# Last slots in a new order, expert rows turned in front of the down product, and places read one expert ahead

**Trace summary.** One profiled execution on the slowest core, in us unless ns is written; L12 is line 12 of the kernel. 1 busy time (PEld: TensorE's weight loads), 2 busy tenths in 40 slices (PEclk: granted clock), 3 DMA queues, 4 the chain that ended last, 5 costly groups with the idle time before them and its releaser, 6 DMA issues.

```text
span 1057.7 us, 10906 instructions
## 1 busy us (share of the span) xinstructions
PE 866.6 (82%) x3053; PEld 429.0 (41%) x3053; DVE 729.1 (69%) x1317; ACT 561.4 (53%) x885; POOL 734.4 (69%) x636
## 2 busy tenths in 40 slices
PE   4389998998999899999999996686643897989750
PEld 2034443433444343444444442244321465666530
DVE  3679998898888889888989898475552432222216
ACT  5358876775767577768787885553311121222110
POOL 3899988997999877898989896436626015545550
PEclk9689999998999899999999998786666787888775
DMA  7835444644636535535353440211211013232317
GB/s 222 237 91 141 121 115 126 168 115 114 180 103 159 148 102 135 150 80 143 96 136 104 113 126 1 59 41 61 80 53 51 23 31 101 81 94 79 101 35 238
DMA packets 89673, 115.19 MB, mean 109 GB/s; under 512 B 12960, under 2 KB 47238, under 8 KB 89614
## 3 DMA queue, kind: packets, MB, share of 16 engines
q1 hardware_dynamic: 80672, 102.87, 35.7%
q0 software_dynamic: 4608, 9.51, 2.7%
q10 hardware_dynamic: 4334, 2.13, 0.7%
HBM read 22.02 MB, written 21.14 MB: 41 GB/s over the span
## 4 chain that ended last, share of the span: by engine, by line
PE 56%; issue 14%; DVE 10%; DMA 5%; POOL 5%; SPq 3%; ACT 3%; another core or an unknown queue 3%; DVEq 0%; POOLq 0%; ACTq 0%
PE ps L1149 7%; PE ps L642 6%; PE ps L1075 6%; PE ps L1170 4%; PE ps L1130 4%; PE ps L1136 4%; DVE wnum L1526 3%; PE ps L1102 3%; PE ps L1116 3%; PE ps L1110 2%; POOL kv L951 2%; PE ps L1100 2%; PE ps L1127 2%; DMA kv<-expert_in_scratch 2%
## 5 line engine op out<-in xcount | busy, mean ns | idle before, releaser
L951 POOL TENSOR_TENSOR kv<-kv,kT 128x1024 f32<-128x1024 f32 x128 | 306.3, 2394 | 63.4 <-DMA kv<-vT 46.6
L1520 DVE TENSOR_TENSOR_SCAN kvsum<-kv,ps 128x256 f32<-128x256 f32 x256 | 166.9, 673 | 9.9 <-POOL kv L956 9.9
L956 POOL TENSOR_TENSOR kv<-kv 128x512 f32<-128x512 f32 x128 | 165.9, 1307 | 0.0
L633 POOL DMA_INDIRECT pair_out_scratch<-kv,idx_y x80 | 76.8, 960 | 126.3 <-DVE kv L772 103.2
L1526 DVE TENSOR_TENSOR wnum<-kvsum,ps 128x1024 f32<-128x1024 f32 x128 | 154.2, 1204 | 1.0
L1149 PE MATMUL ps<-u,w 128*128 128x512 f32 x256 | 122.3, 600 | 1.5 <-issue 0.9
L1365 ACT ACTIVATE hT<-ps,bias_h 128x512 f32<-128x512 f32 x128 | 84.6, 690 | 36.8 <-PE ps L1149 36.8
L1075 PE MATMUL ps<-u,wqkv 128*128 128x512 f32 x192 | 96.7, 629 | 5.5 <-ACT u L1281 3.3
L1170 PE MATMUL ps<-wnum,gather_e 128*32 128x512 f32 x512 | 69.2, 613 | 14.0 <-DVE wnum L1526 7.5
L619 POOL DMA_INDIRECT expert_in_scratch<-wnum,scat_u x64 | 62.9, 983 | 20.4 <-issue 17.9
L1149 PEld LDWEIGHTS ps<-u,w 128*128 128x128 f32 x256 | 48.7, 192 | 63.9 <-issue 54.7
(11 more groups left out here) (243 smaller groups left out, 1693.9 us busy)
## 6 DMA issues: line engine op xcount, KB each, us to landing
kv<-vT SPq DMA_DIRECT2D x256, 256.0 KB, 4.3
expert_in_scratch<-room SPq DMA_DIRECT2D x16, 325.0 KB, 4.8
kv<-expert_in_scratch SPq DMA_DIRECT2D x16, 325.0 KB, 2.9
pair_out_scratch<-room SPq DMA_DIRECT2D x16, 256.0 KB, 4.5
wnum<-x SPq DMA_DIRECT2D x16, 256.0 KB, 2.8
kv<-pair_out_scratch SPq DMA_DIRECT2D x8, 512.0 KB, 4.3
x<-in_L_attn_x_dram SPq DMA_DIRECT2D x8, 256.0 KB, 4.3
mod<-mod_scratch SPq DMA_DIRECT2D x1, 2048.0 KB, 9.8
```

Source lines behind the costliest of these rows:

```text
L633: pool.indirect_dma_start(out=y_dram, out_offset=bass.IndirectOffsetOnAxis(ap=idx_y[:, par, j:j + 1], axis=0), in_=yes[:, par, j * P:(j + ...
L951: pool.tensor_tensor(pair, pair, kT[:, par:par + 1, :].to_broadcast([P, 2, S]), ALU.mult).then_inc(kv_weighed, 1)
L956: pool.tensor_tensor(even_, even_, odd_, ALU.add).then_inc(kv_done, 1)
L1520: dve.tensor_tensor_scan(kvsum[:, i, 1:PAIRS + 1], kv[:, par, i, 0:PAIRS], ps_q[:, 0:PAIRS], 0.0, ALU.add, ALU.bypass).then_inc(kvsum_done, 1)
```

**Old kernel.**

| | before |
|---|---|
| timed runs | 1045.79, 1048.8, 1053.61 us |
| median | 1048.8 us |
| profiled execution | 1059.5 us, its span 1057.7 us |
| mean granted clock of TensorE | 0.881 of full |
| busy in the span | PE 866.6 us (82%), POOL 734.4 (69%), DVE 729.1 (69%), ACT 561.4 (53%) |
| logits of row 2 done, slot 33 ends | 700.5 us |
| first shared product, first expert turn | 717.5 us, 852.4 us |
| end of the last down product | about 1021 us |

**Reference program.**

```python
mod = (silu(c) @ wmod)                  # per row: sa, ca, ga, sb, cb, gb
h = layernorm(x) * (1 + ca) + sa
for l in range(4):                      # attention net
    q, k, v = h @ Wq + bq, h @ Wk + bk, h @ Wv + bv
    att = causal_linear_attention(elu(q) + 1, elu(k) + 1, v)   # 16 heads of 8
    h = ln(h + att @ Wo + bo)
    h = ln(h + gelu(h @ W1 + b1) @ W2 + b2)                    # 128 -> 512 -> 128
x = x + ga * ln(h, gf, bef)
h = layernorm(x) * (1 + cb) + sb
# mixture of 16 experts (128 -> 176 -> 128), two per token, capacity C = 640
vals, idx = top_k(softmax(h @ router_w + router_b), 2)          # vals normalised
pos = running count of the earlier picks of the same expert     # within = pos < C
expert_inputs[idx, pos] = h                                     # scatter of token rows
expert_outputs = (silu(in @ w_gate) * (in @ w_up)) @ w_down     # per expert
routed = sum over k of expert_outputs[idx, pos] * vals * within
shared = (silu(h @ sw_gate) * (h @ sw_up)) @ sw_down
x = x + gb * (h + shared + routed)
```

**Change tried.**

1. **Drain order.** Slots 33 to 42 get a function of their own, `drain_slot(k)`, on PE, ACT and DVE, with another order of the same calls; some calls of slots 31 and 32 move too. Row 0's "g" root goes from POOL to ACT and its row pass to DVE. Row 1's normalising pass stands at the end of slot 32 on ACT, row 2's between the gelus of slot 33. DVE's gain of row 0 moves from the end of slot 31 to its middle. PE makes the shared product of a row first in its slot, then the down product of the row before, then routes, turns and logits.
2. **Two halves of hid and sil.** They lie in `kT` and `vT` now, `hid` once for even and once for odd rows.
3. **Shared output.** DVE adds the down product to `Hr` in place, one instruction. The gain and the addition to x follow in the expert stage, one row behind each of the experts 0 to 7.
4. **Experts.** PE turns the rows of expert e+1 in front of the down product of e-1.
5. **Places.** POOL copies places and weights of expert e+1 in front of the scatters of expert e (`labels`).

The diff, cut to its core (the old order of the drain is in the functions above):

```diff
         CONSTS_ALL = CONSTS + 11
         DRAIN = STEPS
         F_ROOTS = {DRAIN + 1: (3, 4), DRAIN + 2: (5,), DRAIN + 3: (6,), DRAIN + 4: (7,)}
-        G_ROOTS = {DRAIN + 2: (3, 4), DRAIN + 3: (5,), DRAIN + 4: (6,), DRAIN + 5: (7,)}
+        G_ROOTS = {DRAIN: (0,), DRAIN + 2: (3, 4), DRAIN + 3: (5,), DRAIN + 4: (6,), DRAIN + 5: (7,)}
         MERGED = STEPS - 4
...
         swg = sb("swg", [P, 3 * P])
         swd = sb("swd", [P, 2, D])
-        sil_a, sil_b, hid_a, hid_b = (hT[:, j, :] for j in range(FC))
-        ysh = w2[:, 0, :, :]
...
-            def scatter_outputs(e, par):
+            def labels(e, par):
                 wait(pool, y_scat[par], ((e - par) // 2) * (16 * CT))
                 pool.wait_ge(xe_load[par], ((e - par) // 2 + 1) * 16)
+                wait(pool, q["ye_sb"], e - 1)
                 pool.tensor_copy(idx_y[:, par, :], xes[:, par, :, D]).then_inc(q["idx_ready"], 1)
                 pool.tensor_copy(weight_y[:, par, :], xes[:, par, :, D + 1]).then_inc(q["idx_ready"], 1)
+            def scatter_outputs(e, par):
                 pool.wait_ge(q["idx_ready"], 2 * e + 2)
                 pool.wait_ge(q["ye_sb"], e + 1)
                 for j in range(CT):
                     pool.indirect_dma_start(
                         out=y_dram, out_offset=bass.IndirectOffsetOnAxis(ap=idx_y[:, par, j:j + 1], axis=0),
                         in_=yes[:, par, j * P:(j + 1) * P], in_offset=None).then_inc(y_scat[par], 16)
+            labels(0, 0)
             for e in range(E):
+                if e < E - 1:
+                    labels(e + 1, (e + 1) % 2)
                 scatter_outputs(e, e % 2)
...
             def expert(e, par):
                 hidden(e, par, 0)
+                if e < E - 1:
+                    transposes(e + 1, 1 - par)
                 if e > 0:
                     down(e - 1, 1 - par)
-                if e < E - 1:
-                    transposes(e + 1, 1 - par)
                 hidden(e, par, 1)
...
             dve.wait_ge(q["shd_ps"], b + 1)
-            wait(dve, q["xsh_done"], b)
-            dve.tensor_tensor(ysh[:, :, :], ps[:, 5, :].rearrange("p (n d) -> p n d", d=D), Hr[:, tile_rows(b), :], ALU.add
+            dve.wait_ge(hs_load[b % RING], 32 * (b // RING + 1))
+            dve.wait_ge(q["ht_ps"], b + 1)
+            dve.tensor_tensor(Hr[:, tile_rows(b), :], ps[:, 5, :].rearrange("p (n d) -> p n d", d=D), Hr[:, tile_rows(b), :], ALU.add
                               ).then_inc(q["ysh_step"], 1)
-            dve.wait_ge(q["ysh_step"], 2 * b + 1)
-            dve.tensor_tensor(ysh[:, :, :], ysh[:, :, :], wide(mod[:, b:b + 1, 3, :]), ALU.mult).then_inc(q["ysh_step"], 1)
-            dve.wait_ge(q["ysh_step"], 2 * b + 2)
-            dve.tensor_tensor(X[:, tile_rows(b), :], X[:, tile_rows(b), :], ysh[:, :, :], ALU.add).then_inc(q["xsh_done"], 1)
+        def dve_shared_gain(dve, b):
+            dve.wait_ge(q["ysh_step"], b + 1)
+            dve.tensor_tensor(Hr[:, tile_rows(b), :], Hr[:, tile_rows(b), :], wide(mod[:, b:b + 1, 3, :]), ALU.mult).then_inc(q["ysh_gain"], 1)
+            dve.wait_ge(q["ysh_gain"], b + 1)
+            dve.tensor_tensor(X[:, tile_rows(b), :], X[:, tile_rows(b), :], Hr[:, tile_rows(b), :], ALU.add).then_inc(q["xsh_done"], 1)
...
                     dve.tensor_tensor(ehid_a[:, par, part], esil_a[:, :], ps[:, 2, 0:HC], ALU.mult).then_inc(q["eha_done"], 1)
+                if e < B:
+                    dve_shared_gain(dve, e)
             experts(dve, expert)
...
                     label_empty(k - 4)
                 if k == DRAIN:
                     gain_and_add(pool, 1, "f")
-                    pool_last_root(pool, 0, "g")
                     gain_and_add(pool, 2, "f")
-                    gain_and_add(pool, 0, "g")
                     pool_last_root(pool, 1, "g")
...
-                if k == DRAIN + 1:
-                    pe_turn_rows(pe, 1)
                 if here(C):
...
+            def drain_slot(k):
+                s = k - DRAIN - 1
+                if s == 0:
+                    attention_out(k - 2)
+                    variance1(k - 2)
+                    turn_x(k - 4)
+                    ffn_out_first(k - 3)
+                    pe_route(pe, 0)
+                    ffn_out_rest(k - 3)
+                    ffn_in(k - 2, 0, k)
+                    ffn_in(k - 2, 1, k)
+                    pe.wait_ge(lvar1_done, STEPS)
+                    variance2(k - 3)
+                    ffn_in(k - 2, 2, k)
+                    pe_turn_rows(pe, 1)
+                    ffn_in(k - 2, 3, k)
+                    pe_logits(pe, 1)
                     pe_turn_rows(pe, 2)
-                    pe_logits(pe, 1)
                     pe_logits(pe, 2)
-                if k == DRAIN + 2:
+                if s == 1:
+                    ffn_out_first(k - 3)
+                    ffn_out_rest(k - 3)
+                    turn_x(k - 4)
+                    pe.wait_ge(lvar2_done, STEPS - 1)
+                    variance2(k - 3)
                     pe_turn_rows(pe, 3)
                     pe_route(pe, 1)
                     pe_turn_rows(pe, 4)
                     pe_logits(pe, 3)
                     pe_logits(pe, 4)
-                if k in (DRAIN + 3, DRAIN + 4, DRAIN + 5):
-                    pe_turn_rows(pe, k - DRAIN + 2)
-                    pe_logits(pe, k - DRAIN + 2)
-                if k > DRAIN + 2 and k in ROUTE_SLOT:
-                    pe_route(pe, ROUTE_SLOT.index(k))
-                if 0 <= k - SHARED_SLOT < B:
-                    pe_shared(pe, k - SHARED_SLOT)
-                if 1 <= k - SHARED_SLOT <= B:
-                    pe_shared_down(pe, k - SHARED_SLOT - 1)
-            for k in range(SLOTS):
+                if 0 <= s - 1 < B:
+                    pe_shared(pe, s - 1)
+                if s == 2:
+                    turn_x(k - 4)
+                if 0 <= s - 2 < B:
+                    pe_shared_down(pe, s - 2)
+                if s in (2, 4, 5):
+                    pe_route(pe, s if s == 2 else s - 1)
+                if s in (2, 3, 4):
+                    pe_turn_rows(pe, s + 3)
+                    pe_logits(pe, s + 3)
+            for k in range(DRAIN + 1):
                 slot(k)
+            for k in range(DRAIN + 1, SLOTS):
+                drain_slot(k)
...
+                if k == DRAIN:
+                    act_last_root(act, 0, "g")
+                    keep_x(Er)
                 if k + 2 < B:
...
-                        if k == DRAIN and j in (0, 1):
-                            act_last_normalise(act, j, "g")
-                        if k == DRAIN + 1 and j == 2:
-                            act_turned_rows(act, 1)
                 if here(Er) and LAST_ROW <= Er < MERGED:
...
+                    keep_x(k - 4)
+                if k in ROUTE_SLOT:
+                    act_route(act, ROUTE_SLOT.index(k))
+                if s == 0:
+                    act.preload_act_table_set("gelu_and_others")
+                    keep_y2(k - 3)
+                    gelu(k - 2, 0)
+                    gelu(k - 2, 1)
                     act_last_normalise(act, 2, "g")
-                if k == DRAIN + 1:
+                    gelu(k - 2, 2)
+                    act_turned_rows(act, 1)
+                    gelu(k - 2, 3)
                     act_turned_rows(act, 2)
-                if k == DRAIN + 2:
+                if s == 1:
...
                     newton(Bq)
+                if k == DRAIN - 1:
+                    gain_and_add(dve, 0, "f")
+                if k == DRAIN:
+                    dve_last_row(dve, 0, "g")
+                    dve_last_stats(dve, 1, "g")
+                if here(Bq):
...
                     dve_last_stats(dve, 3, "f")
                     dve_last_stats(dve, 4, "f")
-                if k == DRAIN + 1:
+                    dve_last_stats(dve, 2, "g")
+            def drain_slot(k):
+                s = k - DRAIN - 1
+                if s == 0:
+                    attention(k - 2)
+                    dve_choose(dve, 0)
                     norm2(k - 4)
-                    dve_choose(dve, 0)
                     dve_last_row(dve, 3, "f")
-                    norm1(C)
+                    norm1(k - 2)
                     dve_place(dve, 0)
                     dve_last_stats(dve, 3, "g")
                     dve_last_row(dve, 4, "f")
                     dve_last_stats(dve, 4, "g")
                     dve_last_stats(dve, 5, "f")
-                if k == DRAIN + 2:
+                if s == 1:
                     norm2(k - 4)
+                    dve_choose(dve, 1)
                     dve_last_row(dve, 3, "g")
-                    dve_choose(dve, 1)
                     dve_last_row(dve, 5, "f")
+                    dve_place(dve, 1)
                     dve_last_row(dve, 4, "g")
-                    dve_place(dve, 1)
                     dve_last_stats(dve, 5, "g")
                     dve_last_stats(dve, 6, "f")
-                if k == DRAIN + 3:
+                if s == 2:
```

(23 more changed lines are left out.)

109 lines of the change are left out of this document (58 added, 51 removed).

**Effect.** Change in run time: -5.1%.

The changed kernel takes a median of 996.41 us (994.66 to 1006.46, 4 runs) against 1051.2 for the kernel before (1045.79 to 1059.2, 4 runs): a ratio of 0.949, 95% interval 0.940 to 0.958. The forecast was 996. Medians in this document are of all executions; the ratios and their intervals leave out executions more than 1.5% above the fastest of their kernel.

The account below looks back on a forecast made before the run. Waits bound the drain, and PE work nearly bound the experts. From the profiled 1059.5 us, 60 off in the drain, 15 off in the experts and 11 added for late PE results gave 996; 8-in-10 range 976 to 1032.

Parts of the forecast that it names:

- DVE's gain of row 0: Slot 31: moved to mid slot it takes 1.37 us, and row 30's attention comes 1.5 us earlier.
- Slots 32 and 33: Before the drain: ACT's table load 12.8 us earlier, at 663.4; the 24.3 us behind it stay; slot 33 ends at 687.7.
- The slots to the last scatter: Drain: shared net starts at 708.5 us, place(3) is ready at 754, the last three scatters end at 786.
- The two chains, 792, without a hold: Drain: PE's and POOL's chains meet, first expert turn at 792 instead of 852, 60 us off.
- The hold, +11: Drain: DVE gets finished PE products late, behind POOL's scatters; 11 us added, ends 0 and 30.
- Rival 1: Drain: PE's results are held until the scatters end; 27 of 60 us gained, total 1018 to 1030; chance 0.20.
- Experts, -15: Expert stage: 9.5 us per expert instead of 10.6, 15 us off; ends 0 and 32.
- Shared output, 0: Sixteen DVE instructions moved behind experts 0 to 7 cost 0; with cover gone, 11 us.
- The sum: Whole kernel: 1059.5 - 60 - 15 + 11 = 995.5, so 996 us; 53 us less than the median, 5%.
- Rival 2: Expert stage: PE stays at its lower clock throughout, +64 us, total 1075, slower than before; chance 0.05.
- rival 3: Drain and experts: waits only change names; 9 us and half the expert gain stay, total 1033; chance 0.08.

Follow-up runs that it names:

- e10: The changed kernel, with POOL waiting before each row's scatter until the row before has landed: 975.05 us, 0.929 of the kernel before.
- e6: The changed kernel with two POOL pauses: row 6's scatter waits until DVE has taken down row 4, row 7's until down row 5: 979.13 us, 0.933 of before.
- e3: The changed kernel with places copied early but PE's old expert order, down product in front of the turn: 990.95 us, 0.946 of before.
- e7: The changed kernel with the gain and addition of the shared output back behind each row's down product in the drain: 989.67 us, 0.943 of before.
- e4: The kernel before with both expert edits (turn first, places early) and the old drain: 1031.69 us, 0.984 of before.
- e8: The changed kernel with DVE's gain of row 0 at the end of slot 31 again: 995.63 us, 0.947 of before.
- e5: The changed kernel with only the first of eight indirect DMAs issued for each of rows 5 to 7: 974.89 us, 0.929 of before.
- e12: The kernel before, with POOL waiting before each row's scatter until the row before has landed: 1027.5 us, 0.980 of before.

**Why the prediction was right, step by step.**

**DVE's gain of row 0.** Taken at 1.37 us, measured 1.10; the move worth 1.5, measured 1.8 up to slot 33. Here the measurement is nearer to the Trainium skill (SBUF — State Buffer, "Who interferes with whom") than I had it: 0.4 us over the 0.69 that such an instruction takes elsewhere, about the half microsecond that I had worked out from the rule; the POOL product that ran when it started ended 0.5 us later, at 629.7. At the end of the slot the three other profiles show 1.84, 2.66 and 2.66, that is 1.2 to 2.0 us over it; the 5.15 us of the earlier trace rows were one execution's.

**Slots 32 and 33.** ACT's load that opens slot 33 forecast 12.8 us earlier. From slot 32's load to it was 39.3 us and is 24.2: 15.0. Slot 32's load before:

```profile
636.96 1.28 ACT L1377 ACT_TABLE_LOAD   x1
```

And after, with slot 33's load and the last logits of that slot:

```profile
634.29 1.28 ACT L1407 ACT_TABLE_LOAD   x1
...
658.50 1.28 ACT L1454 ACT_TABLE_LOAD   x1
...
683.60 0.40 PE L497 MATMUL ps<-rw,kv 128*128 128x16 f32 x2
```

The 24.3 us behind it became 25.5, so slot 33 ends at 684.0, forecast 687.7; 2.7 of these 3.7 us lie ahead of slot 32.

**The slots to the last scatter.** The shared net began at 706.1 (forecast 708.5), place(3) released POOL at 758.1 (754), the scatters ended at 789.5 (786). Each lies within about 4 us. In front of place(3) stands the hold at row 6's logits, which the forecast did not have there.

**The two chains, 792, without a hold.** e10 takes most of the hold away and has its first turn at 792.99. PE's chain is the shorter one in e6 and e10; the load of the rows is what the first turn waits for.

**The hold, +11.** This step was mis-sized. Between the changed kernel and e10 D differs by 20.1 us, and the first turn came at 811.3, 19 behind 792. I had priced the hold at its 14.7 us less a part of the old profile's surplus. Left out were that PE resumes at a low clock (0.58) with rows still owed, and the earlier hold at row 6's logits. POOL did not scatter without a gap from 732 to 786 either: it issued 16 indirect DMAs until 749.8, and 24 from 758.8 on. The range's upper end, 30, held it. Rival 1 named the mechanism, and is between: of the 60 us, 41 were gained and not 27.

**Experts, -15.** Mis-sized the other way: X fell by 23.5. The terms for the load held (0.9, 3.0), but from the start of the turn to the end of the down product it is 4.7 us (875.06 to 879.8), where I took 5.1 to 5.6: the down product takes 4.1 and the turn 0.77, and they overlap a little. So the period is 8.6 to 8.7 where the clock stays high and 8.91 in the mean, not 9.5; 14 x (10.6 - 8.9) = 24. By the medians the stage gave 18, nearer to the 15. The reasoning also gave PE's new order a part in it that e3 shows it doesn't have: it makes the chain through the down product tighter, and only the early places keep that harmless.

**Shared output, 0.** e7 agrees.

**The sum.** 49 net in the drain became 41, of which 2.7 lie ahead of slot 32, and 15 in the experts became 23.5: two errors of 8 us with opposite signs, so 64 forecast and 64.6 measured in the profiles is luck to that degree. The 41 leans on one profile as well: e4, with the same old drain, has a D 7.9 us shorter than the kernel before, about as much as that profile lies above its median (8.3). In the medians the change took 54.8 us off, 53 forecast. Rival 2 did not come (clock 0.94, not lower); nor rival 3.

Two things stay open. Which of the drain's edits gave its gain (the order of the calls, the two halves of `hid`, row 0's root and pass) no run separates: only the shared gain (e7) and row 0's gain (e8) were put back alone, and neither costs anything in the median. And why PE's results are held isn't known. Shown is that the length of POOL's unbroken run of indirect DMAs decides whether they are (e5, e6, e10, e12). Whether it is PE's signal that is late or PE's work, while its record runs ahead, isn't shown. The Trainium skill (SBUF — State Buffer, "Who interferes with whom") says, of the ports of SBUF, that PE and ACT never wait on anyone; by that no SBUF port would keep PE's work back. No run here tests it.

**What to carry to other kernels.**

Where an engine waits for a product that PE's record shows done, look at what POOL issues meanwhile: here a pause of about 2 us after every eight indirect DMAs, a few microseconds of POOL's time in all, gave 19 to 21 us, in two different orders of the program. When a load waits for a buffer, ask which instruction frees it and what stands in front of that instruction on its engine; moving two copies of 0.2 us ahead of five scatters shortened the stage by 24 us (18 in the medians). And undo each part alone: one of the two expert edits gained nothing, and would have cost 124 us without the other.

**What the runs showed of the hardware.**

- In runs of 24 indirect DMAs on POOL without a gap (one each 1.26 us), DVE got a down row of PE 13.1 to 21.1 us after the end in PE's record, in seven profiles with the changed drain. In runs of 16 it was 1.5 to 8.4 us, a part of it DVE's own work. With gaps of 1.7 us after every eight, no row from row 2 on was more than 0.6 us late (e10). With rows 5 to 7 cut to one each, down row 4 was not late at all (e5).
- TensorE's granted clock fell in the expert stage of e3 while PE was busy all of the 110 us shown: mean 0.92, turns of 0.77 us at one level and 1.33 at the other.
- The start of slot 32 varied by 17.6 us between profiles whose programs are alike up to there.
